# A recommendation tower on one core: another order for the first pairs

**Trace summary.** One profiled execution on the slowest core, in us unless ns is written; L12 is line 12 of the kernel. 1 busy time (PEld: TensorE's weight loads), 2 busy tenths in 40 slices (PEclk: granted clock), 3 DMA queues, 4 the chain that ended last, 5 costly groups with the idle time before them and its releaser, 6 DMA issues.

```text
span 658.1 us, 7277 instructions
## 1 busy us (share of the span) xinstructions
PE 602.4 (92%) x2634; PEld 192.6 (29%) x2634; DVE 528.1 (80%) x281; ACT 391.4 (59%) x631; POOL 453.6 (69%) x306
## 2 busy tenths in 40 slices
PE   1765497789999999999999999999999999999998
PEld 1211122223333333333333333333333333333343
DVE  1065198499989898999999898989898999899700
ACT  0200254386767676767677776858586867677231
POOL 5367365488989788878788878888598855267300
PEclk9997698989999999999999999999999999999999
DMA  4193969594959595968778695949494939450000
GB/s 134 40 226 71 238 168 248 155 236 112 249 129 238 118 249 127 233 148 211 162 204 177 186 198 162 219 146 218 136 222 113 246 92 248 109 97 0 9 8 1
DMA packets 38413, 103.44 MB, mean 157 GB/s; under 512 B 13764, under 2 KB 22856, under 8 KB 30184
## 3 DMA queue, kind: packets, MB, share of 16 engines
q1 hardware_dynamic: 28900, 98.72, 60.8%
q0 software_dynamic: 8192, 2.11, 3.4%
q10 hardware_dynamic: 1284, 2.13, 1.0%
HBM read 97.69 MB, written 4.20 MB: 155 GB/s over the span
## 4 chain that ended last, share of the span: by engine, by line
PE 84%; another core or an unknown queue 5%; issue 4%; ACT 2%; POOL 2%; ACTq 1%; DVE 1%; DMA 1%; SPq 0%; DVEq 0%; POOLq 0%
PE acc L660 65%; PE pair_sum L596 8%; PE pair_sum L576 5%; POOL gath L325 2%; PE pair_sum L640 2%; PE rep L746 2%; PE rep L738 1%; PE rep L739 1%; ACT rep L480 1%; DVE prod L399 1%; ACTq L445 1%; DMA gath<-in_tables,rows_sb 0%; ACT prod_pool L501 0%; SPq L245 0%
## 5 line engine op out<-in xcount | busy, mean ns | idle before, releaser
L399 DVE TENSOR_TENSOR prod<-m_rep,rep 128x2048 f32<-128x2048 f32 x223 | 494.5, 2281 | 56.3 <-DMA m_rep<-x_scratch 28.5
L660 PE MATMUL acc<-prod,w_sb 128*64 128x512 f32 x1792 | 406.0, 602 | 18.3 <-DVE prod L399 13.7
L480 ACT COPY rep<-state 32x512 f32<-32x512 f32 x488 | 283.4, 581 | 59.3 <-DVE prod L399 43.3
L325 POOL DMA_INDIRECT gath<-in_tables,rows_sb x256 | 243.1, 949 | 101.5 <-issue 75.2
L660 PEld LDWEIGHTS acc<-prod,w_sb 128*64 128x64 f32 x1792 | 124.9, 138 | 290.9 <-issue 274.4
L336 POOL TENSOR_TENSOR prod_pool<-m_rep,xb 128x2048 f32<-128x2048 f32 x32 | 146.3, 4571 | 51.7 <-PE acc L660 26.1
L336 POOL TENSOR_TENSOR prod_pool<-x_rot,x_rep 128x2048 f32<-128x2048 f32 x14 | 64.1, 4578 | 9.4 <-DMA x_rot<-x_scratch 9.2
L660 PE MATMUL acc<-prod_pool,w_sb 128*64 128x512 f32 x256 | 60.4, 592 | 0.0
L473 ACT ACTIVATE sums_sq<-pair_sum 128x1024 f32<-128x1024 f32 x30 | 30.8, 1027 | 45.5 <-PE pair_sum L576 25.4
L452 ACT ACTIVATE state<-pair_sum 128x512 f32<-128x512 f32 x16 | 9.6, 597 | 74.2 <-PE pair_sum L640 58.9
L576 PE MATMUL pair_sum<-x0c,sel_sb 32*128 32x512 f32 x120 | 35.7, 672 | 13.8 <-issue 9.5
(11 more groups left out here) (52 smaller groups left out, 102.9 us busy)
## 6 DMA issues: line engine op xcount, KB each, us to landing
m_rep<-x_scratch SPq DMA_DIRECT2D x64, 1024.0 KB
x_rot<-x_scratch SPq DMA_DIRECT2D x30, 512.0 KB
x_rep<-x_scratch SPq DMA_DIRECT2D x15, 512.0 KB
gath<-in_tables,rows_sb POOLq DMA_INDIRECT x256
x_scratch<-gath SPq DMA_DIRECT2D x31, 128.0 KB
x0c<-x_scratch SPq DMA_DIRECT2D x26, 64.0 KB
w_sb<-in_w ACTq DMA_DIRECT2D x2, 512.0 KB
m_rep<-z_sb SPq DMA_DIRECT2D x12, 64.0 KB, 2.3
```

Of the source, the lines that this page charges most:

```text
L325: pool.indirect_dma_start(out=gath[p % 2][:, g, :], out_offset=None, in_=tables, in_offset=bass.IndirectOffsetOnAxis(ap=rows_sb[:, n:n + 1 ...
L399: nc.vector.tensor_tensor(prod[:, number % RING], in0, in1[:, None, :].to_broadcast([128, 2, PAIR]), ALU.mult).then_inc(unit_ready, 1)
L480: last = nc.scalar.copy(rep[v][M * q:M * q + M, CHUNK * a:CHUNK * a + CHUNK], state[l - 1][K * a + M * v:K * a + M * v + M, :])
L660: last = nc.tensor.matmul(acc[K * a:K * a + K, :], w, src[:, k, CHUNK * a:CHUNK * a + CHUNK], start=start and k == 0, stop=stop and k == 1)
```

**Starting point.**

| | us |
|---|---|
| Time, median of 3 runs (652.08 to 654.23) | 653.85 |
| The profiled execution's own time | 659.91 |
| Its span | 658.1 |
| TensorE busy (share of the span) | 602.4 (92%) |
| VectorE busy | 528.1 (80%) |
| GpSimd busy | 453.6 (69%) |
| ScalarE busy | 391.4 (59%) |

**Reference program.**

```python
e = jnp.stack([tbl_0[ids[:, 0]], ..., tbl_31[ids[:, 31]]], axis=1)   # 1024 x 32 x 16
x0 = xk = e
for W in (W0, W1, W2):                    # (32, 32, 64), (32, 64, 64), (32, 64, 64)
    xk = jax.nn.relu(jnp.einsum('bmd,bhd,mhk->bkd', x0, xk, W))
    outs.append(jnp.sum(xk, axis=2))
z = jnp.concatenate(outs, axis=1)         # 1024 x 192
h = jnp.concatenate([z, dense_ctx], axis=1)
h = jnp.maximum(h @ W_top1 + b_top1, 0.0)
h = jnp.maximum(h @ W_top2 + b_top2, 0.0)
y = h @ W_top3
```

**Change tried.** The tiles of layers 1 and 2 have another assignment of rows to partitions: partition n holds row n // 4 + t in place of 2 * (n // 8) + t, and the weights are put in the same order. Pair 2 takes all its layer-0 terms from sums, as pair 0 does, and has no x tiles and no x product. GpSimd issues 4 gathers once pair 0's first squares are done, and 52 in one row once its layer 0 is done, where before it issued 16 there, 40 more between units, and a layer-0 product between those. The selecting matmuls, squares and layer-0 parts of pairs 1 and 2 stand behind other units; slot 0's activation stands ahead of pair 1's squares; the first half of the replicated state of slots 2 and 3 is copied by TensorE and not by ScalarE. In layer-1 slots four gathers stand in front of GpSimd's unit.

```diff
+COPIED = 3
+BURST = 4
-EARLY = 1
+SUMS_ONLY = (0, 2)
...
+def sums_of(p):
+    return ST if p in SUMS_ONLY else QB
...
 def sums_to(p):
-    return QB * (p - 1)
+    return sum(sums_of(_p) for _p in range(1, p))
+
+def rows_to(p):
+    return p + 1 - sum(_p <= p for _p in SUMS_ONLY)
...
-SUMS_AT = (0, 3)
+def sums_at(i):
+    return (2, 4) if i == POOL_FROM else (1, 4)
...
-POOL_SEQ = [("x", 2)]
+POOL_SEQ = []
...
-                if p >= EARLY:
-                    if p > EARLY:
-                        x_multiplied(sp, p - 1)
+                if p not in SUMS_ONLY:
+                    if p > 1:
+                        x_multiplied(sp, p - 2 if p - 1 in SUMS_ONLY else p - 1)
...
-                    src = bass.AP(row.tensor, row.offset, [[2 * PAIR, 128 // T], [0, T], [1, 2 * PAIR]])
+                    src = bass.AP(row.tensor, row.offset, [[PAIR, M], [0, Q], [1, 2 * PAIR]])
                     sp.dma_start(m_tiles(p, 2 * j, 2), src).then_inc(m_in[p % M_BUFS][j], 16)
...
             gather(0, FIRST_RUN)
+            pool.wait_ge(first_sq, 1)
+            gather(FIRST_RUN, BURST)
             pool.wait_ge(l0_done, 1)
-            gather(FIRST_RUN, 2 * GPP - FIRST_RUN)
-            for n in range(7):
-                pool.wait_ge(unit_ready, 2 * n + 1)
-                gather(2 * GPP + 4 * n, 4)
-            layer0_product(2)
-            for n in range(7, 10):
-                pool.wait_ge(unit_ready, 2 * n + 1)
-                gather(2 * GPP + 4 * n, 4)
-            ahead = 72
+            ahead = 4 * GPP + 2 * BURST
+            gather(FIRST_RUN + BURST, ahead - FIRST_RUN - BURST)
             for i in range(POOL_FROM, NS):
                 l, p = SLOTS[i]
                 if l == 1:
+                    gather(ahead, 4)
                     units(i)
-                    gather(ahead, 4)
                     if p + 1 < NP:
                         layer0_product(p + 1)
...
-                if i == 1:
-                    dve.wait_ge(x_in, 16 * (1 + XT))
-                    nc.vector.tensor_tensor(prod_pool[:, 1], x_rot[:, :, :], x_rep[:, None, :].to_broadcast([128, XT, PAIR]),
-                                            ALU.mult).then_inc(second_x, 1)
...
+                    if (i, n) == (1, 4):
+                        dve.wait_ge(x_in, 16 * (1 + XT))
+                        nc.vector.tensor_tensor(prod_pool[:, 0], x_rot[:, :, :], x_rep[:, None, :].to_broadcast([128, XT, PAIR]),
+                                                ALU.mult).then_inc(early_x, 1)
...
             def square(p, n):
                 act.wait_ge(sums_ready, sums_to(p) + n + 1)
                 act.wait_ge(l0_done, p)
-                nc.scalar.activation(sums_sq[:, n, :], pair_sum[:, :], SQUARE).then_inc(sq_ready, 1)
+                t = n if p in SUMS_ONLY else XT + n
+                dst = prod_pool[:, p - 1, t, :] if t < XT else sums_sq[:, t - XT, :]
+                nc.scalar.activation(dst, pair_sum[:, :], SQUARE).then_inc(sq_ready, 1)
...
             relu0(0)
+            relu_slot(0)
             square_x(1)
             square(1, 0)
+            replicate(1, 1)
             square(1, 1)
-            relu_slot(0)
-            replicate(1, 1)
             relu0(1)
...
                 if i == 2:
                     square_x(2)
-                    square(2, 0)
-                    square(2, 1)
+                    for n in range(ST):
+                        square(2, n)
                     relu0(2)
...
-                    replicate(i + 1, 0)
+                    if i + 1 > COPIED:
+                        replicate(i + 1, 0)
                     copy_xb(i + 1)
...
-                pe.wait_ge(state_ready[l], 1)
-                if i > 0:
-                    pe.wait_ge(unit_ready, UNIT_BASE[i])
+                pe.wait_ge(state_ready[l], p + 1)
+                if i == 1:
+                    pe.wait_ge(unit_ready, UNIT_BASE[1])
+                elif i > 1:
+                    pe.wait_ge(unit_ready, UNIT_BASE[i - 1] + v0_units(i - 1))
...
-                    if i >= 3 and l == 1 and p + 1 < NP and n in SUMS_AT:
-                        pair_sums(p + 1, SUMS_AT.index(n))
-                    if i == 0 and n in (5, 6):
-                        pair_sums(1, n - 5)
+                    if i >= 3 and l == 1 and p + 1 < NP and n in sums_at(i):
+                        pair_sums(p + 1, sums_at(i).index(n))
                     if (i, n) == (0, 7):
                         copy_state(1, 0)
+                        pair_sums(1, 0)
+                    if (i, n) == (1, 0):
+                        pair_sums(1, 1)
+                    if (i, n) == (1, 4):
                         layer0_sums(1)
-                        layer0_rest(1)
-                    if (i, n) == (1, 7):
-                        pair_sums(2, 0)
-                    if (i, n) == (2, 1):
-                        pair_sums(2, 1)
-                    if (i, n) == (2, 2):
+                    if i == 2 and n in (0, 1, 2, 4):
+                        pair_sums(2, (0, 1, 2, 4).index(n))
+                    if (i, n) == (2, 5):
                         layer0_sums(2)
-                    if (i, n) == (2, 3):
-                        layer0_rest(2)
+                    if i in (1, 2) and n == 5:
+                        layer0_rest(i)
+                    if i in (1, 2) and n == 6:
+                        copy_state(i + 1, 0)
...
-        return np.asarray(w).reshape(M, 2 * M, K)[(2 * (n // T) + t) % M, M * v + n % M]
+        return np.asarray(w).reshape(M, 2 * M, K)[(n // Q + t) % M, M * v + n % M]
```

More of the change, by code:

```diff
@@ L188, in build @@
         diag_half = sem("diag_half")
-        second_x = sem("second_x")
+        early_x = sem("early_x")
         xsq_ready = sem("xsq_ready")
@@ L221, in x_multiplied @@
             if p == 1:
-                eng.wait_ge(second_x, 1)
+                eng.wait_ge(early_x, 1)
             else:
@@ L332, in product @@
                 if at < POOL_RING:
-                    pool.wait_ge(l0_done, at + 1)
+                    pool.wait_ge(l0_done, at + 2)
                 else:
@@ L339, in layer0_product @@
             def layer0_product(p):
-                pool.wait_ge(x_in, 16 * (1 + XT) * (p - EARLY + 1))
+                pool.wait_ge(x_in, 16 * (1 + XT) * rows_to(p))
                 product(POOL_AT[("x", p)], x_rot[:, :, :], x_rep)
@@ L574, in pair_sums @@
                     pe.wait_ge(sq_ready, sums_to(p) + n)
+                t = n if p in SUMS_ONLY else XT + n
+                sel_of = sel0_sb[:, t, :] if t < XT else sel_sb[:, t - XT, :]
                 for a in range(2):
-                    last = nc.tensor.matmul(pair_sum[:, CHUNK * a:CHUNK * a + CHUNK], sel_sb[M * a:M * a + M, n, :],
+                    last = nc.tensor.matmul(pair_sum[:, CHUNK * a:CHUNK * a + CHUNK], sel_of[M * a:M * a + M, :],
                                             x0c[p % 2][M * a:M * a + M, :], start=True, stop=True)
@@ L627, in layer0_sums @@
                 pe.wait_ge(sq_ready, sums_to(p + 1))
+                if p in SUMS_ONLY:
+                    for t in range(XT):
+                        layer0_tile(half_sb[:, t, :], prod_pool[:, p - 1, t, :], t == 0, False)
                 for t in range(QB):
-                    layer0_tile(w0_sb[:, XT + t, :], sums_sq[:, t, :], t == 0, False)
+                    layer0_tile(w0_sb[:, XT + t, :], sums_sq[:, t, :], p not in SUMS_ONLY and t == 0, False)
             def layer0_rest(p):
[L632 to L637, removed]
+                if p not in SUMS_ONLY:
+                    x_multiplied(pe, p)
+                    at = 0 if p == 1 else POOL_AT[("x", p)] % POOL_RING
+                    for t in range(XT):
+                        last = layer0_tile(w0_sb[:, t, :], prod_pool[:, at, t, :], False, False)
+                    if p > 1:
+                        last.then_inc(pool_used, 1)
+                diag = wdiag0_sb if p in SUMS_ONLY else wdiag_sb
                 pe.wait_ge(xsq_ready, p + 1)
                 for a in range(2):
-                    last = nc.tensor.matmul(acc0[K * a:K * a + K, :], wdiag_sb[M * a:M * a + M, :],
+                    last = nc.tensor.matmul(acc0[K * a:K * a + K, :], diag[M * a:M * a + M, :],
                                             xsq[M * a:M * a + M, :], start=False, stop=True)
@@ L644, in copy_state @@
             def copy_state(i, v):
-                l = SLOTS[i][0] - 1
-                pe.wait_ge(state_ready[l], 1)
-                if i > 0:
-                    pe.wait_ge(unit_ready, UNIT_BASE[i])
+                l, p = SLOTS[i][0] - 1, SLOTS[i][1]
+                pe.wait_ge(state_ready[l], p + 1)
[3 more added lines that the diff above has]
+                    pe.wait_ge(unit_ready, UNIT_BASE[i - 1] + v0_units(i - 1))
                 for a in range(2):
```

**Effect.** New time over old: 0.9729, so faster.

The changed kernel takes 635.71 us (635.55 to 635.8), the kernel before, beside it, 653.62 us. The ratio is 0.9729, with a 95% interval of 0.9712 to 0.9746: 17.9 us less. The profiled execution took 635.55 us, with a span of 633.6 us.

A forecast was written before the change was run, and what follows sets the result against it. TensorE, busy the whole time from 160 us on, bounds the kernel, so savings lie ahead of that: slot 3 from 131.87 to about 110 keeps 21 us, 653.85 - 21 = 633 us, range 622 to 645.

The forecast's parts named there:

- The 21 us of the forecast: Slot 3's start, 131.87 us, could come at 104, about 110 after 6 us taken off; 21 us kept.
- Slot 1 starts about 20 us earlier once pair one's sums stand behind slot 0's state copy: TensorE finishes slot 0's last unit, activation (0.6 us) and copy (1.1 us) directly; slot 1 starts near 62, not 81.98.
- ScalarE begins pair one's square only at 73.53 us: Before slot 1, TensorE waits for x0c until 59.50, then for this square; its delay might return elsewhere in slot 1.
- the first term, 20 us: VectorE's slot 1 start moves from 81.98 us to near 62, about 20 us earlier.
- After that the data must keep up: Slots 1 and 2: pair one gathered about 5 us earlier, copies arriving within slot 1; pair two without 1.5 MB x loads.
- the 5 us of the forecast: With 20 gathers issued before or just after layer 0, pair one is gathered about 5 us earlier.
- the terms named, 62, 18 and 2.3: Slot 1 on VectorE: start near 62 us, eight products 18 us, x product 2.3 us; end near 84.
- TensorE is full from slot 3 on, so what is saved ahead of it is kept: TensorE is full from slot 3's start on, so the 21 us saved ahead of it are kept.
- The way to slower: Layer-1 slots: four gathers (5 us) delay GpSimd's unit; 2 us late in 14 slots loses 28 us, 661; slower 0.07.

**Why the prediction was right in its time and wrong in its main reason.**

The forecast was 633 us (622 to 645) and the time is 635.71 us. The reason that it gave first, that pair one's sums stood in the way of slot 1, is not the cause: with these sums moved and nothing else, the kernel gains nothing (654.43 us beside 654.98). The main cause is one that the forecast left out: the new assignment of rows to partitions makes the replicated loads about twice as fast. Put alone into the kernel before, it takes 641.53 us beside 654.98 (ratio 0.9808, 0.9788 to 0.9827); taken alone out of the changed kernel, the time rises from 635.71 to 643.35 us. The rest of the change without the new rows also gains, 11.6 us (643.35 beside 654.98). By the medians the new rows are the larger part, 13.4 us alone; the interval of the rest (0.9776 to 0.9889) is too wide to settle that order.

That the time fell into the range is in part luck. The 21 us of the forecast are the start of slot 3 (a slot is one layer of one pair of column chunks), moved from 131.87 us, as the first profile shows it, to 110. In a second profile of the kernel before, slot 3 starts at 117.65. From there the same 110 would have given some 8 us and a time of about 646, outside the range. A start that was too late made up for two gains that the forecast had no term for: faster loads, and a wait of TensorE behind slot 3 that went away.

- **Slot 1 starts about 20 us earlier once pair one's sums stand behind slot 0's state copy.** This step failed as the source of the gain. With those sums and squares moved, and the x product behind slot 1's fifth unit, the kernel takes 654.43 us (ratio 1.0004, 0.999 to 1.0019), although slot 1 starts at 61.50 us. The early start is given back: TensorE waits 7.49 us for pair two's gathered rows and 3.79 us for its product, and slot 3 starts at 120.84 us. A second profile of the kernel before has it at 117.65.

- **ScalarE begins pair one's square only at 73.53 us.** That wait belonged to one profiled execution, which took 659.91 us beside a median of 653.85. Profiled again (652.36 us), the same kernel begins that square at 61.84 us, 0.04 us after the matmuls' end. The size of the first term, 20 us, rested on it: slot 1 really started at 75.94, not at 81.98. What held it last there was VectorE's x product, which stands ahead of slot 1 and waited for x tiles until 73.73 us, while the state's copy was done at 69.96; the forecast doesn't name this wait. The sign was in the row itself: the wait's end was put down to "remote", the page's chain put 5% of the span down to another core or an unknown queue on a one-core kernel, and the execution was 6 us over the median.

- **After that the data must keep up.** It was the right question. Pair one's copies are issued at 50.67 us where they were at 55.75, the 5 us of the forecast. But the blocks of four were given no price. With blocks of eight in the changed kernel the stretch from 62 to 74 us moves 235 GB/s with the transfer engines 0.96 busy; with blocks of four it moves 374 at 0.99. The median packet of 8 KB takes 600 ns with blocks of eight and 309 ns with blocks of four in the transfer records of the kernels before and after; packets of 4 KB, nearly all of them for the x tiles, took 159 ns in either. Slot 2 was forecast near 84 us (the terms named, 62, 18 and 2.3, add up to 82.3) and slot 3 at 104 to 110, and they began at 81.07 and 107.37. With slow transfers the same order of work comes to 84.56 and 115.72.

- **TensorE is full from slot 3 on, so what is saved ahead of it is kept.** Right for the changed kernel: from slot 3's start to the end it took 526.2 us there, 526.2 with the new rows alone in the kernel before, and 526.3 with the old rows in the changed kernel. In the second profile of before it took 533.0: TensorE waits 5.37 us for pair three's rows, and its granted clock is then 0.50 from 127 to 133 us. So the 17.0 us between the spans (650.6 and 633.6) are 10.3 us ahead of slot 3 (117.65 and 107.37) and 6.8 us, rounded, within it. New rows alone account for 4.5 of the first and all of the second; the rest alone, without them, for 1.9 of the first and also all of the second.

- **The other parts.** The new rows and the rest each gain much alone (13.4 and 11.6 us) and together 17.9 rather than 25, mostly because either one takes away the same late wait for pair three. The moved sums add nothing that can be measured, alone or with the new rows (640.08 with both, 641.53 with the new rows alone, overlapping intervals); the changed kernel with these sums alone put back was not run, so what they are worth beside the other parts is open. The remainder is the early gathers in a row, pair two without x loads (97.14 MB in the load queue for 98.72) and TensorE's copies; how it divides among them is open.

- **The way to slower, gathers in front of GpSimd's unit.** It did not come: TensorE's idle time ahead of GpSimd's products of tiles is 0.0 us over 256 matmul records.

**What to carry to other kernels.**

Ask of transfer engines that are busy what rate they reach: a stretch at 1.00 busy and 216 to 232 GB/s, as in the two profiles of before from 100 to 120 us, is slow transfer, where another pattern of reads moved 374 at 0.99. How often and from where a replicated load reads its rows can be worth more than the order of the work. Moving work out of the way of one wait gains only if what is next in the chain has its data; follow the chain to the point from which the last engine hardly waits again (slot 3 in the changed kernel, but only 127 us in the second profile of before) and price the change there. Before a wait of one profiled execution carries a forecast, compare that execution's own time with the median, and distrust a wait whose end the trace can't name.

**What the hardware showed that was not expected.**

A source pattern alone halved the rate of a packet. Blocks of eight partitions that read one row of 8 KB took 600 ns a packet, which is 13.7 GB/s for each of 16 engines; blocks of four took 309 ns, or 26.5. Cutting the blocks of eight into reads of 4 KB left the queue's share at 58.9%, so the length is not the reason; whether repetition or row pitch is, these runs don't tell.

The Trainium skill (DMA: Bandwidth & Descriptors, "Specifications") puts the ceiling of the fabric at 435 GB/s over 16 engines, from which an estimate for one engine is 27.2 GB/s. The packets of 309 ns agree with it at 26.5 GB/s; the blocks of eight ran at half of it with the engines shown as busy.

During steady work none of this counts: from 160 to 300 us TensorE is busy 140.00 of 140 us with the transfer engines at 0.75 (before) and at 0.52 (after). The faster pattern paid only ahead of that, where TensorE and VectorE still wait for loads.

A wait cost more than its own length: in the second profile of before, TensorE's granted clock stood at 0.50 (1.2 GHz of 2.4) from 127 to 133 us, right behind its wait of 5.37 us for pair three's rows, and 14 of its matmuls fell into that stretch, where 28 did with the new rows alone at a clock of 1.00.
